# Unread TensorE products inside waits, and five moves, in a two-block attention and expert kernel

**Trace summary.** One profiled execution on the slowest core, in us unless ns is written; L12 is line 12 of the kernel. 1 busy time (PEld: TensorE's weight loads), 2 busy tenths in 40 slices (PEclk: granted clock), 3 DMA queues, 4 the chain that ended last, 5 costly groups with the idle time before them and its releaser, 6 DMA issues.

```text
span 569.1 us, 9772 instructions
## 1 busy us (share of the span) xinstructions
PE 465.7 (82%) x3471; PEld 270.0 (47%) x3471; DVE 343.3 (60%) x1088; ACT 271.6 (48%) x468; POOL 100.8 (18%) x111
## 2 busy tenths in 40 slices
PE   0789089795899797799797998897679799989997
PEld 0213033332234433234434886246667528867786
DVE  8793876748868888978988336044884314520232
ACT  2246242661473574474476345735252664444341
POOL 5000320003021010344010500170114140004000
PEclk9779669896599999599999799799877979999899
DMA  6680100001000001003000112110011310111000
GB/s 181 216 250 0 53 2 0 1 1 53 1 1 1 1 1 54 0 12 98 1 1 1 38 40 76 28 37 1 20 43 34 106 53 1 39 34 39 1 18 20
DMA packets 31973, 22.14 MB, mean 39 GB/s; under 512 B 5672, under 2 KB 28472, under 8 KB 31928
## 3 DMA queue, kind: packets, MB, share of 16 engines
q1 hardware_dynamic: 29528, 17.90, 10.9%
q0 software_dynamic: 1536, 3.15, 1.9%
q10 hardware_dynamic: 864, 0.47, 0.3%
HBM read 13.98 MB, written 7.54 MB: 38 GB/s over the span
## 4 chain that ended last, share of the span: by engine, by line
PE 56%; DVE 29%; ACT 10%; issue 4%; DMA 1%; ACTq 0%; DVEq 0%
DVE q_feat L1431 8%; PE ps L1851 8%; PE ps L1788 7%; PE ps L1697 5%; ACT probs L827 3%; PE ps L1877 3%; PE ps L1883 3%; PE ps L1775 2%; PE ps L1776 2%; PE ps L1832 2%; PE ps L1835 2%; PE ps L1778 2%; PE ps L1777 2%; PE ps L1829 2%; PE ps L1861 2%
## 5 line engine op out<-in xcount | busy, mean ns | idle before, releaser
L1431 DVE TENSOR_REDUCE q_feat<-ps 128x6 f16<-128x924 f32 (+1 forms) x96 | 94.1, 1016 | 45.9 <-PE ps L1877 33.2
L827 ACT ACTIVATE probs<-ps 128x1024 f32<-128x1024 f32 x80 | 78.1, 1026 | 21.9 <-PE ps L1835 14.3
L1788 PE MATMUL ps<-ew,hidden 128*128 x360 | 52.6, 293 | 0.0
L1877 PE MATMUL ps<-k_blocks,q_hi_t 64*128 64x462 f16 (+1 forms) x192 | 37.8, 395 | 17.6 <-DVE q_feat L1431 12.1
L1775 PE MATMUL ps<-tile_hot,eb_rows 128*128 128x128 f16 x180 | 42.1, 234 | 7.6 <-ACT slot_t L749 7.6
L1788 PEld LDWEIGHTS ps<-ew,hidden 128*128 128x128 f32 x360 | 46.2, 201 | 1.8 <-issue 1.0
L1776 PE MATMUL ps<-slot_t,ew_hi 128*128 128x128 f16 x180 | 42.2, 235 | 0.0
L1777 PE MATMUL ps<-slot_t,ew_hi 128*128 128x128 f16 x180 | 42.1, 234 | 0.0
L1778 PE MATMUL ps<-slot_t,ew_lo 128*128 128x128 f16 x180 | 42.1, 234 | 0.0
L749 ACT ACTIVATE slot_t<-ps 128x256 f16<-128x256 f16 x45 | 17.3, 384 | 51.4 <-PE ps L1762 51.2
L817 ACT ACTIVATE q_op<-ps 128x512 f16<-128x512 f16 x32 | 19.0, 594 | 45.6 <-PE ps L1898 45.6
(11 more groups left out here) (305 smaller groups left out, 893.4 us busy)
## 6 DMA issues: line engine op xcount, KB each, us to landing
slot_rows<-slots_in SPq DMA_DIRECT2D x9, 256.0 KB, 3.4
slots_out<-hidden SPq DMA_DIRECT2D x9, 256.0 KB, 2.3
hidden<-moe_w_dram SPq DMA_DIRECT2D x1, 2048.0 KB, 8.7
slots_in<-slot_rows SPq DMA_DIRECT2D x2, 960.0 KB, 7.5
x_in<-x_dram SPq DMA_DIRECT2D x4, 256.0 KB, 2.8
out_dram<-y_sum SPq DMA_DIRECT2D x4, 256.0 KB, 2.2
slot_rows<-slots_in SPq DMA_DIRECT2D x3, 192.0 KB, 4.2
slots_out<-hidden SPq DMA_DIRECT2D x3, 192.0 KB, 2.1
```

The source lines that it names most:

```text
L827: nc.scalar.activation(probs[:, slot:slot + 2, :], bank(2 * (k % 2), 2).rearrange("p (c t) -> p c t", c=2), ACT.Exp).then_inc(exped[l].sem, 1)
L1431: nc.vector.tensor_reduce(shift[:, :, h0:h0 + n], scores.rearrange("p s (h k) -> p s h k", k=KEYS), AX_X, ALU.max, negate=True).then_inc(m ...
L1788: mm = nc.tensor.matmul(slot_out_bank(m, k)[:, at:at + D], slot_hidden[:, k % 2, c], ew2_flat[:, c * D:][:, bass.ds(first_of[m, k], D)], s ...
L1877: mm = nc.tensor.matmul(bank(2 * (m % 2) + s)[:, 0:n * KEYS], q_hi_t[rows, t * P:(t + 1) * P], k_blocks[l][rows, h0:h0 + n, :].rearrange(" ...
```

**Starting point.**

- median of 3 runs: 567.69 us (566.56 to 569.32)
- profiled execution: 571.2 us, its span 569.1 us
- busy: TensorE, VectorE, ScalarE, GpSimd: 82%, 60%, 48%, 18%
- mean granted TensorE clock: 0.889 of full
- chain that ended last: TensorE 56%, VectorE 29%, ScalarE 10%, issue 4%, DMA 1%
- granted clock in 75-90, 150-165, 225-240, 405-420 us: 0.76, 0.76, 0.52, 0.77

**Reference program.**

```python
x = x + _L0_xattn_ref(_layernorm(x), ctx_1024, ctx_1024, mask)     # 16 heads of 8, masked
x = x + _L0_ffn_ref(_layernorm(x), w1, conv_w, conv_b, w2)         # 128 -> 512, 3-tap conv, SiLU, quantised, -> 128
x = x + _L1_xattn_ref(_layernorm(x), ctx_1024, ctx_1024, Wq, ...)  # 16 heads, projected
x = x + _L1_ffn_ref(_layernorm(x), centroids, Wp, ..., W2, b2)     # 8 experts, 2 per token
...
h = jax.nn.gelu(jnp.einsum('bnd,edf->bnef', x, W1) + b1, approximate=False)
y = jnp.einsum('bnef,efd->bned', h, W2) + b2
out = jnp.einsum('bne,bned->bnd', comb, y)
```

**Change tried.**

`keep_busy(n, i)` issues n products of 512 columns into bank i that nothing reads; it is called at places where TensorE waits, mostly in periods -1, 0 and 1. `sort_constants` and `low_expert_weights` go ahead of `second_query` on VectorE in period 0. The slot items of sequence 1 in period 3 are spread over other points, with a new one behind `second_query`. In period 3 the weight transposes and their copy go behind the first two token scores. Slot transposes of sequence 0 swap their two banks, and fewer of them wait for the sort. The dense GELU writes over the exponentials' buffer in place of `hidden`, without the waits for the last slot stores. A GpSimd wait is added in period -1.

```diff
+        dense_hidden = probs[:, 0:2 * CH].rearrange("p (r c) t -> p r c t", r=2)
...
-            return bank(5 if k % 2 else 7)
+            return bank(5 if (k + (m == 0)) % 2 else 7)
...
-    1: [((3, "conv_3"), 2), ((3, "hidden_1"), 4), ((3, "hidden_3"), 2), ((3, "down"), 4), ((3, "norm2"), 3),
-        ((3, "query"), 3), ((3, "key_features"), 6)]
+    1: [((3, "conv_2"), 1), ((3, "conv_3"), 2), ((3, "hidden_1"), 2), ((3, "hidden_3"), 2), ((3, "norm2"), 8),
+        ((3, "query"), 2), ((3, "query1"), 4), ((3, "key_features"), 3)]
...
# GpSimd
+                    if p < 0:
+                        wait(pool, xq_out, a, 2 * TILES)
...
# ScalarE
-                wait(act, slot_y, DENSE - 1, SLOT_TILES)
-                for n in range(LOADS):
-                    wait(act, slots_stored[n], DENSE - 1, 16)
...
-                    nc.scalar.activation(hidden[:, e % 2, c], hidden_bank(n), ACT.Gelu, bias=eb1[:, n:n + 1],
+                    nc.scalar.activation(dense_hidden[:, e % 2, c], hidden_bank(n), ACT.Gelu, bias=eb1[:, n:n + 1],
...
-                if choice:
+                if choice and p != DENSE:
                     weights_by_expert(m)
...
                     for n in range(3 * TILES):
+                        if p == DENSE and n == 2:
+                            weights_by_expert(m)
...
# VectorE
                 if choice:
                     route_distances(m)
+                elif second:
+                    sort_constants()
+                    low_expert_weights()
                 if second:
                     second_query(b)
...
-                elif second:
-                    sort_constants()
-                    low_expert_weights()
-                else:
+                elif not second:
...
+                    if p == DENSE:
+                        maxima(b, 1, range(2, 4))
                     if choice:
                         start_sum(m)
...
# TensorE
+            def keep_busy(n, i):
+                for _ in range(n):
+                    nc.tensor.matmul(bank(i), ident16[:], ones16[:].unsqueeze(1).broadcast_to([P, TILES, P]),
+                                     start=True, stop=True)
...
-                        if k % 2 == 0 and m + 1 < DENSE and not early(m, k):
+                        if m == 0 and k == 0:
+                            wait(pe, k_ready[1], p, 1 + PER_GROUP)
+                        if (m, k) in ((0, 1), (1, EARLY)):
                             wait(pe, sort, m + 1, BASE_STEP)
...
# first maxima
                     token_scores(a, 0, n)
+                    if a == 0 and n < 3 * TILES - 1:
+                        keep_busy(1, 4)
...
# hidden_transposes
-                wait(pe, hq_whole, b, t + 1)
                 if t >= 2:
                     wait(pe, hqt_out, b, t - 1)
+                    if t == 2 and b != DENSE:
+                        keep_busy(4, CONV_BANKS[t])
+                wait(pe, hq_whole, b, t + 1)
...
# period 0, start
+                    keep_busy(4, 0)
                     q_transposes(a, 0)
+                    keep_busy(3, 0)
...
                     key_features(a, 0)
+                    keep_busy(8, 4)
                     pe.wait_ge(s_bit, 2)
...
                 if first:
+                    wait(pe, maxed[0], a, 3 * TILES - 1)
+                    keep_busy(4 if p < 0 else 1, 0)
                     feature_transposes(a, 0, TILES - 1)
-                slots_at(p, "down")
+                    keep_busy(3, 0)
...
# second attention
                     key_features(b, 1)
                     if first:
+                        wait(pe, qh_out[1], b, 1)
+                        keep_busy(4, 6)
                         wait(pe, attn_out[0], a, 2)
...
                         token_scores(b, 1, n)
-                        if n == 1 and choice:
-                            bias_products(m)
-                        if n == 3 and not choice:
+                        if choice:
+                            if n == (1 if first else 3):
+                                bias_products(m)
+                            if n == 1 and not first:
+                                wait(pe, x2_out, b, TILES)
+                                weight_transposes(m)
+                        elif n == 3:
                             centroid_transposes()
...
+                        if p < 2 and n < 3 * TILES - 1:
+                            keep_busy(2, 6 if p == 1 or n < 3 else 5 if n > 3 else 4)
                     slots_at(p, "shift")
+                    wait(pe, maxed[1], b, 3 * TILES - 1)
+                    keep_busy(4, 0)
                     feature_transposes(b, 1, TILES - 1)
+                    keep_busy(3, 0)
...
                     transposed_keys(a)
+                    if p < 0:
+                        keep_busy(45, 4)
...
# ahead of period -1
+            pe.wait_ge(s_sort_pool, 2)
+            keep_busy(22, 4)
             q_transposes(0, 0)
```

More of the change, by code:

```diff
@@ L877, in period @@
                     silu_tile(b, 2)
+                    slots_at(p, "conv_2")
                 if first:
@@ L913, in period @@
                 slots_at(p, "query")
+                slots_at(p, "query1")
                 if first:
@@ L1593, in period @@
                         bias_rows()
-                    maxima(b, 1, range(2, 12))
+                    maxima(b, 1, range(4 if p == DENSE else 2, 12))
                     if not choice:
@@ L1697, in output_step @@
                     mm = nc.tensor.matmul(bank(6 + e % 2)[:, t * D:(t + 1) * D],
-                                          hidden[:, e % 2, c, t * P:(t + 1) * P], ew2[:, e, c],
+                                          dense_hidden[:, e % 2, c, t * P:(t + 1) * P], ew2[:, e, c],
                                           start=(c == 0), stop=(c == CH - 1))
@@ L2100, in period @@
                 if second:
-                    if choice:
-                        if not first:
-                            wait(pe, x2_out, b, TILES)
+                    if choice and first:
                         weight_transposes(m)
```

**Forecast.** It took TensorE's waits for VectorE or ScalarE, and the low clock afterwards, as the bound; terms 3.5 + 2 + 4 + 2.5 + 4 + 1 + 1 + 2 = 20 us, taken as 17: 551 us, 8 in 10 between 541 and 562.

**Effect.** The kernel now needs 3.9% less time.

The changed kernel takes 546.57 us (median; 545.78 to 547.33), the kernel before beside it 568.51 us. The ratio is 0.961, 95% interval 0.956 to 0.966: 21.9 us faster. The profiled execution took 547.3 us with a span of 545.2 us.

The account below looks back on a forecast made before the run.

Parts of the forecast that it names:

- unread products give back 5.5 us in the second attentions of periods 0 and 1: Second attentions: products hold TensorE's clock up for weighted values and score pairs, 3.5 us in period 0, 2 us in period 1.
- the start-up's scores and values at clock 0.66 give 4 us: Start-up period: score pairs and values running at granted clock 0.66 gain 4 us from the unread products.
- The convolution of period 0 starting at full clock, 2.5 us: After the 12.9 us TensorE wait in the start-up period, the convolution starts at full clock: 2.5 us.
- Period 3 has no unread products: Period 3: no unread products stand there; only slot items and weight transposes move.
- Period 3's moves, 4 us: Slot items fill the query wait, weight transposes go behind the first maxima; idle time and low clock near 420-435 us: 4 us.
- The bank order, 1 us: Period 2's first slot item: the new order takes a sorting wait off it, 1 us.
- The constants, 1 us: Low expert weights leave VectorE's part of the chain, but the attention outputs needed next come only a little earlier: 1 us.
- the dense experts, 2 us: Dense experts no longer wait for the last slot store of 2.04 us: 2 us.
- The strongest way to slower: Unread products overrun waits at low clock, 45 taking about 22 us in the 12.9 us wait: near 575 us; slower, chance 0.03.

**Why the time came out at 546.6 us, and where the prediction was right and wrong.**

The main cause is the order of the work and its waits, not the unread products. With all 206 of them taken out and every other move kept, the kernel takes 551.6 us: 16 of the 21.9 us stay, at a mean granted clock of 0.901 to 0.913, near the 0.884 to 0.906 of the kernel before. With the products the clock is 0.956 to 0.961, and they are worth 5.0 us. The largest move is that of the slot items in period 3: with the old points the changed kernel takes 553.8 us, 7.2 us more. The old bank order costs 4.1 us and the missing GpSimd wait 2.9 us (the trace shows 2.1 us of that). The dense experts start 2.0 us earlier behind the last routing, by the traces alone. Together that is 21 us, but each of these sizes is uncertain by some 3 us, and they were not all found in separate stages.

**The total, 551 us (541 to 562), was right, by terms that were off in both directions.** The prediction gave 12 of its 20 us to the unread products and 8 us to the moves. The products are worth 5 us, the moves about 16 us. That the errors cancelled was luck.

**Step that failed: unread products give back 5.5 us in the second attentions of periods 0 and 1.** The products did hold the clock there (0.91 in 135 to 150 us, against 0.51 in the kernel without any product), but period 0's stage takes 38.0 us with them, 38.1 us in the kernel before and 37.9 us with no unread product at all; for period 1 the stretch to its outputs takes 85.5, 86.1 and 86.0 us. One of period 0's first two sets of values runs slow in every trace, with or without the products. Where the first set is fast, as in the changed kernel, TensorE arrives 1.8 us early at the transposes of VectorE's quantised input, waits, and runs the following set in 3.39 us instead of 1.85 us. So what the clock gave was taken by a new wait and the low clock behind it. With only the 44 products between these scores taken out, the two stages grew by 1.8 and 0.4 us in the trace and the median by 2.9 us, within its uncertainty.

**Step that failed: the start-up's scores and values at clock 0.66 give 4 us.** The stretch did get 3.8 us shorter, but the kernel with no unread product passes it just as fast (53.5 us against 53.8 us), at a granted clock of 1.00 in 36 to 42 us where the profiled execution of the kernel before had 0.50. The prediction took a stretch of a single execution, whose time of 571.2 us lay above the median of 567.7 us, for a property of the kernel. At least 2.3 us of it were not: the kernel before with only new slot points in period 3 runs the same start-up instructions and took 55.3 us for them instead of 57.6 us. The Trainium skill's page "TensorE: Matmul & The Clock Gate", section "What's actually happening", says that the point of the clock's first rise in a kernel varies from run to run. These two executions agree: TensorE reaches its full rate at 27.5 us in one and at 25.0 us in the other. The rest of the 4.1 us is open: both of these traces show 0.50 in 36 to 42 us, and the kernel without products, which shows 1.00, has two added waits of TensorE.

**The convolution of period 0 starting at full clock, 2.5 us, came out in size, but not where the prediction saw it.** Without the products the two stages from the start-up's outputs to period 0's second attention are 2.3 us longer. But the convolution's first three tap products took 1.45 us in the changed kernel, 1.46 us in the kernel before and 1.46 us without unread products: behind the 45 products TensorE waited another 2.8 us, for GpSimd's key features, and the clock was low again. What got faster stands up to 10 us later: two score products in 0.56 us instead of 0.95 us, the next three tap products in 0.82 us instead of 1.46 us. Which of the unread products did this was not tried.

**"Period 3 has no unread products" was a misreading.** Seven stand around the last maxima there. In that second attention the kernel without products is 2.15 us slower, nearly all of it one set of values at 3.57 us instead of 1.85 us. But three of the five traced kernels that do have the seven also show 3.57 us, as do all three without them, so that they hold the clock there is not shown.

**Period 3's moves, 4 us, were undersized.** The step took idle time and lost clock in the stretch 420 to 435 us for the price, and had weighted values on the chain there; the first of them in that attention run at 455.82 us. The chain ahead of period 3's projection was what counted: the old points put 12 of a sequence's 45 slot items ahead of the projection, with three slots' second products on the chain; the new ones put 7, with one. The stretch from period 2's last attention outputs to period 3's first second-attention maximum is 5.1 us shorter, and 5.0 us shorter with the new points as the only change to the old kernel. Alone they gave 3.7 us in all; in that trace 1.5 us was given back in the second attention behind, 1.0 us of it in the maxima.

**The bank order, 1 us, was undersized**: with the old order the changed kernel lost 2.2 us in its stage, 4.1 us by the medians. The wait that goes is 2.3 us long, and was so in the kernel before. The first slot's products no longer wait for the sort, so TensorE is busy 6.8 of 8 us there instead of 4.5; the banks and the waits were not tried apart.

**The GpSimd wait was left out of the prediction.** It is an added wait and it makes the kernel faster: without it GpSimd's product runs while VectorE makes the quantised input, and a VectorE operation of 0.17 us takes 1.91 us. The price is 2.1 us in the trace, 2.9 us by the medians (549.5 us).

**The constants, 1 us, and the dense experts, 2 us, agree with the traces** (0.9 us from the last first-attention maximum to its outputs in period 0; 2.0 us from the last attention outputs to the first dense GELU; the six traced kernels with these moves all show them, that without unread products too). Neither was tried alone.

**The strongest way to slower did not happen.** The 45 products took 9.7 us where the wait of 12.9 us had been, since TensorE came to them at full clock, and ended 0.2 us behind the quantised input (63.36 us) that the next product waits for.

What stays open: why period 3's first set of values took 1.85 us in two traces and 3.57 us in six, and with that 1 to 3 us of the size of each single move.

**What to carry to other kernels.**

Idle time and a low clock on one engine are worth only what the next engine's wait leaves of them: filling 27 us of TensorE's waits (37.8 us in three rows without the products, 12.6 us of it ahead of the first product of all; 10.3 us with them) was worth 5 us, while taking five slot items out of the way of one projection made the stretch in front of it 5 us shorter with no product added. Before pricing a slow stretch from one profile, hold it against a second execution, above all if the profiled one is slower than the median. Look at which engine an early, off-path instruction collides with: holding GpSimd back by one wait was worth 2 us.

**What the runs showed of the hardware.**

The same start-up instructions took 57.60 us in one execution and 55.32 us in another, with a granted clock of 0.78 and 1.00 in 42 to 48 us. The same sixteen value products took 3.57 us or 1.85 us, with the clock at its low or its high level. A GpSimd product of 2.24 us held up a VectorE operation of 0.17 us until it had ended. And 45 products of 512 columns, back to back at full clock, took 9.7 us: 0.216 us each.
